# Splitting the statistics of h1 into two channel halves and dividing its additions, routing products and rotary table anew among three engines

**Profiler page.** How to read it: one execution, slowest core, us unless ns; L and a number is a source line. 1 busy time by engine, 2 the same in 40 slices (tenths; PEclk the granted TensorE clock), 3 DMA queues, 4 the chain that set the end, 5 groups by cost and what they waited for, 6 DMA issues and landing times.

```text
span 432.3 us, 9073 instructions
## 1 busy us (share of the span) xinstructions
PE 290.1 (67%) x3656; PEld 234.3 (54%) x3656; DVE 297.7 (69%) x774; ACT 196.5 (45%) x476; POOL 127.8 (30%) x134
## 2 busy tenths in 40 slices
PE   0058999349992000469489674588999799899890
PEld 0036778349991000349366364366687568668670
DVE  1892869837657999889897669768449935845312
ACT  1150405657875777594546230544705460540510
POOL 0850405520004998927519200000003000300303
PEclk9997999859997555586695997889999999989996
DMA  8999705803209892199950030000000000000000
GB/s 245 303 263 242 141 8 223 361 2 117 86 3 269 231 383 91 33 244 356 371 196 0 2 100 4 0 2 0 2 3 29 0 2 2 27 3 2 27 2 26
DMA packets 10834, 47.50 MB, mean 110 GB/s; under 512 B 3196, under 2 KB 6439, under 8 KB 7591
## 3 DMA queue, kind: packets, MB, share of 16 engines
q1 hardware_dynamic: 7737, 24.84, 19.6%
q10 hardware_dynamic: 944, 10.49, 7.9%
q0 software_dynamic: 2112, 11.61, 6.9%
HBM read 26.80 MB, written 21.10 MB: 111 GB/s over the span
## 4 chain that ended last, share of the span: by engine, by line
PE 44%; DVE 35%; ACT 7%; DMA 7%; issue 5%; SPq 1%; POOL 1%; DVEq 0%; ACTq 0%; POOLq 0%
PE psum L472 9%; PE psum L638 7%; DMA work<-in_b 7%; PE psum L627 6%; DVE st L1064 5%; PE psum L411 5%; PE psum L608 3%; DVE vec L907 3%; DVE st L1021 2%; DVE h L1188 2%; PE psum L593 2%; DVE work L1230 2%; PE psum L525 2%; DVE work L1232 2%; ACT h L816 1%
## 5 line engine op out<-in xcount | busy, mean ns | idle before, releaser
L1467 POOL DMA_INDIRECT out_rows<-work,small x16 | 15.9, 991 | 171.4 <-DVE work L1328 168.1
L472 PE MATMUL psum<-work 64*64 64x72 f32 x1024 | 39.7, 334 | 12.4 <-DVE work L1050 12.4
L472 PEld LDWEIGHTS psum<-work 64*64 64x64 f32 x1024 | 39.5, 213 | 12.7 <-issue 12.7
L1423 POOL TENSOR_TENSOR work<-h,rwb 128x1024 f32<-128x1024 f32 x15 | 34.7, 2342 | 31.2 <-DVE h L1055 31.2
L411 PE MATMUL psum<-work 128*128 128x256 f32 x96 | 27.0, 438 | 23.0 <-DMA work<-in_img 23.0
L627 PE MATMUL psum<-h 128*128 128x272 f32 x128 | 33.1, 414 | 6.3 <-ACT h L779 6.3
L411 PEld LDWEIGHTS psum<-work 128*128 128x128 f32 x96 | 20.3, 219 | 28.4 <-DMA work<-in_img 23.0
L779 ACT ACTIVATE work<-psum 128x256 f32<-128x256 f32 (+1 forms) x40 | 15.0, 383 | 42.4 <-PE psum L565 31.0
L1055 DVE TENSOR_TENSOR h<-h,work 128x1152 f32<-128x1152 f32 x16 | 21.6, 1357 | 18.0 <-ACT work L733 17.9
L638 PE MATMUL psum<-h,work 128*128 128x272 f32 x128 | 32.7, 402 | 0.0
L478 PE MATMUL psum<-vec,ident 128*64 128x72 f32 x4 | 0.7, 342 | 46.8 <-DVE vec L1079 46.8
(11 more groups left out here) (250 smaller groups left out, 718.5 us busy)
## 6 DMA issues: line engine op xcount, KB each, us to landing
out_rows<-h SPq DMA_DIRECT2D x18, 512.0 KB, 6.8
h<-in_txt ACTq DMA_DIRECT2D x8, 512.0 KB, 21.2
h<-in_txt SPq DMA_DIRECT2D x8, 512.0 KB, 17.5
work<-in_img ACTq DMA_DIRECT2D x1, 1536.0 KB, 8.0
work<-in_img SPq DMA_DIRECT2D x1, 1536.0 KB, 20.9
h<-in_w SPq DMA_DIRECT2D x1, 1024.0 KB, 5.0
work<-in_w SPq DMA_DIRECT2D x1, 1024.0 KB, 5.3
work<-in_wT SPq DMA_DIRECT2D x1, 768.0 KB, 13.6
```

The lines of the kernel that those rows point to most:

```text
L472: ins = mm(o, toep[h, ch // UCH % UHELD, :, ch % UCH], xn[h, :, ch], start=True, stop=True)
L1423: pool.tensor_tensor(rw_products[:, p, :], h0[:, p, :], row1(rwb[:, :], RW_TILE), ALU.mult).then_inc(s["rwprod"], 1)
```

**Starting point.**

| what | value |
|---|---|
| median of 3 runs | 430.56 us (430.19 to 437.21) |
| the profiled execution, its own time | 434.55 us |
| span in its profile | 432.3 us |
| busy: PE, DVE, ACT, POOL | 67%, 69%, 45%, 30% of the span |
| chain that ended last: PE, DVE, ACT, DMA | 44%, 35%, 7%, 7% |
| of the chain: `st` L1064, `vec` L907 | 5%, 3% of the span |
| convolution's matmuls (L472) | 39.7 us, 1,024 of them |

**Task.**

```python
h = concatenate([tokens(x), txt], axis=1)                  # 64 x 144 x 256, fp32
u = layernorm(h)
h = h + silu(conv(u, s4_kernel, axis=0) + D * u)           # this is h1
z = layernorm(h)                                           # mean and variance over 256 channels
w = z @ router_w + router_b                                # one dot product per token
idx = sort(top_k(w, 18).indices[:, :17])                   # 17 tokens of each row
x_sel = z[idx]
x1 = x_sel + softmax(rope(q) @ rope(k).T / 4 + mask) @ v @ wo      # q, k, v from rmsnorm(x_sel), 16 heads
x2 = x1 + gelu(rmsnorm(x1) @ w1) @ w2
h = h + where(w > 18th largest w, 0, z) with x2 * w added at idx
```

**Change tried.** The first eight groups are still added by DVE within the convolution. DVE then takes `bn_stats` of channels 0 to 127 and their moments (`half_moments`), while POOL adds groups 8 to 13; DVE adds groups 14 and 15. After the last addition DVE takes the statistics of channels 128 to 255 and joins the two halves. POOL makes the routing products of 24 positions in place of 60 (ACT sums them), DVE those of 48 in place of 12. The rotary table is spread by ACT, ahead of its share of the storing of h1, and no longer by POOL; POOL scales the projection weights only after `w72`.

```diff
--- before.py
+++ after.py
@@ -62,7 +62,8 @@
 SKIP_ROW = 30000.0
 RW_TILE = 4
 OUT_ACT = 5
-RW_ACT = 15
+RW_ACT = 6
+POOL_ADDS = (8, 14)
 FQ = 64 + FR
 HH = HF // 2
 SETS = ((2, 3), (4, 5), (0, 1), (6, 7), (8,))
...
@@ -290,9 +291,11 @@
             return ins
 
 
-        def added(eng, n):
-
-            eng.wait_ge(s["add"], n)
+        def added(eng, half=None):
+
+            eng.wait_ge(s["add"], NGRP // 2 if half == 0 else NGRP - POOL_ADDS[1] + POOL_ADDS[0])
+            if half != 0:
+                eng.wait_ge(s["addp"], POOL_ADDS[1] - POOL_ADDS[0])
 
         def rows_out(eng):
 
...
@@ -740,7 +743,14 @@
                 x = rp[:, 3].rearrange("p (x d) -> p x d", d=HD)[:, :, k * 8:k * 8 + 8]
                 ins = fn(x, x, ACT.Sin, scale=sign)
             ins.then_inc(s["tabs"], 1)
-            added(act, NGRP)
+            added(act)
+            act.wait_ge(s["tabs"], 1)
+            for k in range(2):
+                for f in range(2):
+                    ins = fn(tab[:, k, :, f, :].rearrange("p b (h d) -> p b h d", d=HD),
+                             rp[:, 2 + f, k * 64:k * 64 + 64].rearrange("p (b o d) -> p b o d", b=NBB, o=1)
+                             .to_broadcast([P, NBB, 8, HD]), ACT.Copy)
+            ins.then_inc(s["tab"], 1)
             keep_rows(act, 1)
 
             for x in range(RW_ACT):
...
@@ -910,6 +920,15 @@
                 link(v.scalar_tensor_tensor(dst_d, dst_d, D / 4.0, dst_d, ALU.mult, ALU.mult))
                 return TT(dst_q, dst_q, dst_d, ALU.add)
 
+            def half_moments(dst_s, dst_q):
+
+                x, d = st[:, :, :], vec[:, V_D, :]
+                TT(dst_s, x[:, :, 1], x[:, :, 4], ALU.add)
+                TT(dst_q, x[:, :, 2], x[:, :, 5], ALU.add)
+                link(TT(d, x[:, :, 1], x[:, :, 4], ALU.subtract))
+                link(v.scalar_tensor_tensor(d, d, D / 8.0, d, ALU.mult, ALU.mult))
+                return TT(dst_q, dst_q, d, ALU.add)
+
             v.memset(eps_ln, LN_EPS)
             v.memset(eps_rms, RMS_EPS)
 
...
@@ -1050,7 +1069,7 @@
                 ins = v.tensor_scalar(xn[:, q, :], h0[:, q, :], vec[:, V_R, q:q + 1], vec[:, V_B, q:q + 1], ALU.mult, ALU.add)
             ins.then_inc(s["xnv"], 1)
 
-            for n in range(NGRP):
+            for n in range(NGRP // 2):
                 v.wait_ge(s["sil"], n + 1)
                 TT(group(h0, n), group(h0, n), group(xn, n), ALU.add).then_inc(s["add"], 1)
                 if n == 2:
...
@@ -1059,21 +1078,35 @@
                     v.wait_ge(s["const"], 80)
                     v.reduce_sum(srw, rwb[:, :], AX)
 
-            added(v, NGRP)
+            added(v, 0)
             for q in range(POS):
-                ins = v.bn_stats(st[:, q, :], h0[:, q, :])
+                ins = v.bn_stats(st[:, q, :], h0[:, q, 0:D // 2])
             link(ins)
-            moments(vec[:, V_S, :], vec[:, V_D, :], vec[:, V_Q, :], st[:, :, :]).then_inc(s["var3"], 1)
+            link(half_moments(vec[:, V_S, :], vec[:, V_Q, :]))
+            for n in range(POOL_ADDS[1], NGRP):
+                v.wait_ge(s["sil"], n + 1)
+                TT(group(h0, n), group(h0, n), group(xn, n), ALU.add).then_inc(s["add"], 1)
+            added(v)
+            for q in range(POS):
+                ins = v.bn_stats(st[:, q, :], h0[:, q, D // 2:D])
+            link(ins)
+            link(half_moments(vec[:, V_A, :], vec[:, V_Z, :]))
+            TT(vec[:, V_Q, :], vec[:, V_Q, :], vec[:, V_Z, :], ALU.add)
+            link(TT(vec[:, V_D, :], vec[:, V_S, :], vec[:, V_A, :], ALU.subtract))
+            TT(vec[:, V_S, :], vec[:, V_S, :], vec[:, V_A, :], ALU.add)
+            link(v.scalar_tensor_tensor(vec[:, V_D, :], vec[:, V_D, :], D / 16.0, vec[:, V_D, :], ALU.mult, ALU.mult))
+            TT(vec[:, V_Q, :], vec[:, V_Q, :], vec[:, V_D, :], ALU.add).then_inc(s["var3"], 1)
             v.wait_ge(s["conv"], NGRP)
             v.memset(ones_b, 1.0)
             v.memset(am[:, 1].rearrange("p b n -> p (b n)"), 0.0).then_inc(s["amz"], 1)
             for q in range(RW_ACT * RW_TILE, POS):
-                v.tensor_tensor_reduce(rw_products[:, q, :], h0[:, q, :], rwb[:, :], 1.0, 0.0, ALU.mult, ALU.add,
+                o = (q + 47 if 32 <= q < 40 else q) * D
+                v.tensor_tensor_reduce(wf[:, o:o + D], h0[:, q, :], rwb[:, :], 1.0, 0.0, ALU.mult, ALU.add,
                                        vec[:, V_W, q:q + 1])
             v.wait_ge(s["rwdot"], 1)
             v.wait_ge(s["std3"], 1)
             link(v.reciprocal(vec[:, V_R, :], vec[:, V_D, :]))
-            v.scalar_tensor_tensor(vec[:, V_B, :], vec[:, V_S, :], -0.5, vec[:, V_R, :], ALU.mult, ALU.mult)
+            v.scalar_tensor_tensor(vec[:, V_B, :], vec[:, V_S, :], -0.25, vec[:, V_R, :], ALU.mult, ALU.mult)
             link(TT(vec[:, V_W, :], vec[:, V_W, :], vec[:, V_R, :], ALU.mult))
             link(v.scalar_tensor_tensor(vec[:, V_W, :], vec[:, V_B, :], srw, vec[:, V_W, :], ALU.mult, ALU.add))
             v.tensor_scalar(vec[:, V_W, :], vec[:, V_W, :], rbias, None, ALU.add).then_inc(s["w72"], 1)
...
@@ -1415,23 +1448,18 @@
 
             pool.wait_ge(s["conv"], UCH // GRP)
             toeplitz(UHELD)
-            added(pool, NGRP)
+            for n in range(*POOL_ADDS):
+                pool.wait_ge(s["sil"], n + 1)
+                TT(group(h0, n), group(h0, n), group(xn, n), ALU.add).then_inc(s["addp"], 1)
+            added(pool)
             pool.wait_ge(s["const"], 80)
             pool.wait_ge(s["conv"], NGRP)
             for x in range(RW_ACT):
                 p = slice(x * RW_TILE, (x + 1) * RW_TILE)
                 pool.tensor_tensor(rw_products[:, p, :], h0[:, p, :], row1(rwb[:, :], RW_TILE), ALU.mult).then_inc(s["rwprod"], 1)
 
-            pool.wait_ge(s["tabs"], 1)
-            pool.wait_ge(s["rwdot"], 1)
-            for k in range(2):
-                for f in range(2):
-                    ins = pool.tensor_copy(tab[:, k, :, f, :].rearrange("p b (h d) -> p b h d", d=HD),
-                                           rp[:, 2 + f, k * 64:k * 64 + 64].rearrange("p (b o d) -> p b o d", b=NBB, o=1)
-                                           .to_broadcast([P, NBB, 8, HD]))
-            ins.then_inc(s["tab"], 1)
-
             pool.wait_ge(s["wload"], 64)
+            pool.wait_ge(s["w72"], 1)
             for c in range(2):
                 pool.tensor_scalar(wsm[:, 0, c], wsm[:, 0, c], lnw[:, c:c + 1], HD ** -0.5, ALU.mult, ALU.mult)
                 pool.tensor_scalar(wsm[:, 1, c], wsm[:, 1, c], lnw[:, c:c + 1], None, ALU.mult)
```

More of the change, by code:

```diff
@@ L244, in build @@
         names = """const s4in rope img pos act_s4 dve x rhs q g k kk tix nolag lag emb embv var std nrm xna xnp xnv zpos er er2 vres dft
-            rwprod rwdot conv sil add wload w1load w2load wready amz mload var3 std3 rows w72 wmov idx idxp idxr ind seldg
+            rwprod rwdot addp conv sil add wload w1load w2load wready amz mload var3 std3 rows w72 wmov idx idxp idxr ind seldg
             oh
@@ L381, in _ @@
             sp.dma_start(base, a["base"]).then_inc(s["tokload"], 16)
-            added(sp, NGRP)
+            added(sp)
             keep_rows(sp, 0)
```

**After the run.** Change in run time: -1.2%.

The changed kernel took 425.54 us (median of 4 runs, 424.89 to 427.31) against 431.29 us of the kernel before on the same chips: a ratio of 0.9877 with a 95% interval of 0.9834 to 0.9921. That is 5.3 us of gain, with an interval of 3.4 to 7.2 us (0.0123 x 431.3, and its ends). Every ratio here leaves out executions over 1.5% longer than the fastest of their kernel (of the kernel before the one of 437.21 us, so that the ratio is not that of the medians, which differ by 5.75 us), and two of the eight executions profiled in this study were such, the one with the halves alone and the one of the changed kernel with the table by POOL.

The account below looks back on a forecast made before the run. DVE was taken to bound the kernel where the change acts; 5.6 us up to the last product plus 1.1 us on five small operations made 6.7 us, passed on whole: 424.0 us, between 419.0 and 430.0 us.

Parts of the forecast that it names:

- The path after the last addition: DVE behind the last addition: statistics 14.2 us, small operations 2.7, memsets 0.7, products 16.6; ends at 170.4 us, giving 5.6 us.
- the rival that the prediction named: Half statistics still take 0.33 us each; last addition at 143 us, routing weights at 441 us; slower by over 2%: 0.08.
- The last addition: End of the convolution: first half's moments wait for POOL's additions until near 132.3 us; last addition ends 0.9 us later.
- Five small operations ahead of the routing weights: DVE's operations that ended at 178.6 us: with POOL at rest they should give 1.1 us more.
- The sum: Whole kernel: 6.7 us of gain, 424.0 us; faster by over 2% 0.24, within 2% 0.68, slower by over 2% 0.08.
- the prediction's last step: Behind the routing weights: the rest of the kernel hangs on them and moves with them, by 6.7 us in sum.
- My first theory after the result: Routing weights: the gain needs statistics to leave the path; new product division alone only moves work from POOL to DVE.

**Why the prediction was right.**

**Main cause.** The kernel gets faster because the routing weights, on which all later work hangs, are ready 7.4 us sooner after the start of the convolution (79.0 us in place of 86.4 us). The largest part of it is not the halving of the statistics but the new balance of products: with 40 products by POOL and 32 by DVE, and nothing else changed, 4.1 of the 7.4 us are there. In the kernel before, POOL's 15 products, four positions each, outlasted DVE's statistics, and DVE's first small addition behind the statistics took 11.24 us, where it takes 0.28 us with POOL at rest. Here is each kernel that was run, measured in the stretch from the first matmul of the convolution to the end of the routing weights:

| what was run | stretch | against before |
|---|---|---|
| kernel before (POOL 60, DVE 12 products) | 86.4 us | |
| before with 24 and 48 products | 86.8 us | +0.4 |
| before with the halves only | 86.7 us | +0.2 |
| before with 40 and 32 products | 82.4 us | -4.1 |
| the same, table by ACT, scaling of weights after the routing weights | 81.3 us | -5.2 |
| changed kernel (halves, 24 and 48, table by ACT) | 79.0 us | -7.4 |
| changed kernel, table and scaling by POOL | 80.1 us | -6.3 |
| changed kernel, POOL's six additions by DVE | 84.4 us | -2.1 |

So, added in this order, 4.1 us are balance, 1.1 us are POOL kept off DVE's small operations, and 2.2 us are the halves with POOL's additions and the division that they allow. The rows account for the last part: 9.6 us of statistics leave the path, while 16 more products cost 5.5 us, five more small moments 1.1 us, and the last addition comes 0.7 us later. The parts don't add up one by one: the halves without new balance give nothing, because POOL's end decides, and the change's 24 and 48 without the halves give nothing, because 36 more products (12.4 us) cost DVE more than the wait (11.0 us) had. The whole time shows that the balance pays (by 40 and 32 alone, a ratio between 0.9773 and 0.9941), but it doesn't separate the later steps: for 40 and 32 alone, for the same with the table by ACT, for the changed kernel, and for the changed kernel with table and scaling by POOL, the ratios are 0.9857, 0.9862, 0.9877 and 0.9808, with overlapping intervals. Everything beyond the 4.1 us rests on the stretch, in one trace of each kernel.

**The path after the last addition: right.** The prediction took 14.2 us of halved statistics, 2.7 us of small moments, 0.7 us of memsets and 48 products of 0.345 us, 34.2 us from the last addition to the last product. It was 33.6 us (136.6 to 170.2 us), of which the statistics took 14.0 us, the ten small moments 2.3 us and the 48 products 16.5 us. The price of a halved `bn_stats`, worked out as 0.20 us from the slope of another operation, is 14.03 / 72 = 0.195 us. With that the rival that the prediction named, a price per instruction, which would have given 441 us, is out.

**The last addition, forecast 0.9 us later: right.** POOL's additions take 2.65 us each, beside a group's 2.46 us of the convolution. They end at 132.9 us, DVE's moments of the first half wait 2.4 us for the last of them (the first of these moments took 2.66 us, and 0.33 us where DVE made all additions), and the last addition ends 43.8 us after the first matmul in place of 43.1 us: 0.7 us later.

**Five small operations ahead of the routing weights, forecast 1.1 us less: right.** They took 2.74 us beside POOL and take 1.63 us with POOL held back. With the table and the scaling back on POOL the stretch was 1.1 us longer again, though only 0.4 us of that fell on these five and 0.7 us on two of the moments.

**The sum, 6.7 us and 424.0 us: right in direction, and somewhat high.** 7.4 us came out in the stretch; the 0.7 us beyond the forecast are the two small misses above, 0.2 us at the last addition and 0.6 us on the path behind it. At the routing weights it was 6.8 us in the two profiled executions, since the convolution began 0.6 us later in the changed kernel's. The whole time fell by 5.3 us, between 3.4 and 7.2 us, to 425.54 us. The 6.7 us lie within that. What separates the two numbers isn't a term of the change that the traces show: the work behind the routing weights is the same but for where POOL's table and scaling fall, and its length was 245.2 to 253.8 us in the eight profiled executions. The largest part of that spread, 60.4 to 65.4 us, lies between the routing weights and the first matmul that gathers the attention's mask, and goes with TensorE's granted clock there, from 0.84 down to 0.76. So the prediction's last step, that the rest of the kernel moves with the routing weights, is neither shown nor refuted to better than about 2 us.

**What the prediction did not see** is that its sum mixes two things. It began with the statistics leaving the path as the source of the gain, and did not ask what the division of products would do by itself. From its own numbers that could be had: POOL's products take 2.31 us per four positions and DVE's 4 x 0.345 = 1.38 us, so as long as POOL ends last, each instruction taken from POOL saves 0.93 us. That holds until POOL ends with the statistics, ten instructions in place of fifteen, 5 x 0.93 = 4.65 us. The run with 40 and 32 products measured 4.1 us, because the statistics' own end caps what can be won: the wait falls by 11.0 us and 20 more products cost 6.9 us. My first theory after the result made the same mistake and allowed this run less than 2.5 us.

**What to carry to other kernels.**

When two engines share a set of independent pieces and one of them also has a fixed job before it, move pieces until both end at the same time before any work is restructured; here one number gave 4.1 of 7.4 us, while each half of the change alone gave nothing (the stretch was 0.4 and 0.2 us longer). More is not better: with whole statistics, 60, 40 and 24 products by POOL gave 86.4, 82.4 and 86.8 us. After work has been taken off the path, set that number anew, because the balance point has moved (from 40 and 32 to near 24 and 48, where POOL's products and DVE's second half of statistics both end at 150.6 us; no run tried another division beside that one). Work that only fills an engine, such as spreading a table or scaling weights, goes where it doesn't meet the small dependent operations of the critical engine; judge it by the stretch in the trace, since 1 us can't be seen in the whole time of a kernel of which one stage alone varied from 60.4 to 65.4 us.

**What the runs showed of the hardware that was not expected.**

**POOL and DVE keep each other waiting, but not always piece by piece.** With the halves alone and products left at 60 and 12, each of nine small DVE operations with two inputs in SBUF took one of POOL's products, 2.3 to 2.5 us, and got through when it ended. In the kernel before, the same first addition began 0.5 us after the start of a product and lasted 11.24 us, over the ends of four products, until POOL's last one was done. The Trainium skill, "SBUF — State Buffer", section "SBUF: two separate sides", says that DVE operations with two SBUF inputs and GpSimd operations that read SBUF share a port pair that is locked "for the whole instruction". The first case agrees with it, at 2.3 to 2.5 us a piece; the 11.24 us are more than one instruction, so there the measurement goes beyond the page. Why one case lets DVE in between and the other doesn't stays open. It is worth little here: DVE's last small moment comes behind POOL's end in either, and the nine that get through ahead of it made the routing weights 2.1 us earlier than with all ten behind it.

**The statistics and the fused products run beside POOL, but the products starve it.** 72 whole `bn_stats` took 23.6 us both with POOL busy throughout and with POOL done after 13.9 us. DVE's fused products took 0.345 us each in all runs, also beside POOL's copies, while one copy of POOL, 0.61 us by itself, lasted 4.48 us beside 12 of them, 11.99 us beside 32, and 17.33 us beside 48; beside `bn_stats` four copies took 2.29 us in all. So the same pair of engines gives a free overlap or a full stop, depending on the operation.

**A late start was for the most part given back.** In the eight profiled executions, the convolution began between 92.2 and 96.6 us, and the time from the routing weights to the first matmul that gathers the attention's mask was 60.4 to 65.4 us. The two go against each other: 92.2 and 92.8 us go with 65.4, 65.4 and 63.2 us, and 95.1 and 96.6 us with 60.4 and 61.1 us; the three others (93.9 to 95.4 us) lie between, at 63.0 to 64.6 us. The time of that stage goes with its mean granted clock, a mix of the two levels of 1.2 and 2.4 GHz: 60.4 and 61.1 us at 0.84, 63.0 and 63.2 us at 0.81, 64.6 us twice at 0.80, and 65.4 us twice at 0.76. The clock ahead of the convolution, from 34 to 92 us, was 0.88 in the two executions that were granted 0.76 later, and 0.85 in the six others. That a lower clock early goes with a higher one later is what these eight traces show, one of each kernel; no run here was made to find out why.
